# Feed-forward steps placed by a table, and the last weights loaded later and scaled once

## The diff under test

- `MOVED` gives the slots of moved steps for units 0, 1 and 2; `GU_STEPS` gives each column of gate and up its slot. Units 0 and 2 get single columns per slot in part or throughout.
- `xt2` of the first three units comes last in its slot.
- The output weights `wo`, the scales with `s3`, and `w3` are loaded in three steps behind items 8, 10 and 12; GpSimd multiplies `w3` by `s3` once, and the multiplication of each unit's output becomes a copy. The last unit has none: its moments and its subtraction read PSUM.
- In the slot of chunk 0's moments in the last unit, the masks go ahead of the moments.

```diff
--- before.py
+++ after.py
@@ -38,8 +38,10 @@
 LAG = 3
 FIRST_SLOT, BRANCH_SLOT, END_SLOT = -3, GU - 1, (U - 1) * ITEMS + LN3 + 1
 
-BESIDE_LAST = {H1: 19, H1 + 1: 20, H2: 24, H2 + 1: 26, W3: 28, LN3: 29}
-BEFORE_LAST = {W3: 29, LN3: 33}
+MOVED = {0: {H1: 20, H1 + 1: 21, H2: 22, H2 + 1: 23, W3: 29, LN3: 30},
+         1: {GU: 16, H1: 19, H1 + 1: 20, H2: 22, H2 + 1: 23, W3: 29, LN3: 33},
+         2: {GU: 16, H1: 19, H1 + 1: 20, H2: 24, H2 + 1: 24, W3: 26, LN3: 29}}
+GU_STEPS = [(0, 1, 2, 3), (0, 1, 1, 2), (0, 0, 1, 2), (0, 0, 1, 1)]
 CHUNK0_OF_LAST = {WO: 7, LN2A: 9, LN2B: 10, XT2: 13}
 LN_STEPS = {"ln1": 7, "ln2a": 8, "ln2b": 7, "ln3": 8}
 
@@ -53,11 +55,7 @@
             return FIRST_SLOT + 2 + max(0, (off - PROJ) // 2 - 1)
     if u == 1 and off in (LN1, XT, PROJ):
         off += 1
-    if u == U - 2:
-        off = BESIDE_LAST.get(off, off)
-    if u == U - 3:
-        off = BEFORE_LAST.get(off, off)
-    return u * ITEMS + off
+    return u * ITEMS + MOVED.get(u, {}).get(off, off)
 
 
 def chunks(u, n):
@@ -75,13 +73,13 @@
     out = []
     for u in reversed(range(U)):
         steps = [(kind, n, off) for kind, last in (("wo", WO), ("xt2", XT2)) for n, off in parts(u, last)]
-        steps += [("gu", m, GU + m // 2) for m in range(NM)]
         steps += [("h1", n, H1 + n) for n in range(2)] + [("h2", n, H2 + n) for n in range(2)]
         steps += [("w3", 0, W3), ("xt", 0, XT)]
         for g in range(NG):
             steps += [("qk", g, PROJ + 2 * g), ("kv", g, PROJ + 2 * g + 1)]
-        out += [(u, kind, n) for kind, n, off in steps if start_of(u, off) == slot]
-    return sorted(out, key=lambda f: f[1] == "xt")
+        steps = [(kind, n, start_of(u, off)) for kind, n, off in steps] + [("gu", m, start_of(u, GU) + GU_STEPS[u][m]) for m in range(NM)]
+        out += [(u, kind, n) for kind, n, at in steps if at == slot]
+    return sorted(out, key=lambda f: f[1] == "xt" or f[1] == "xt2" and f[0] < U - 1)
 
 
 F_BANKS, A_BANK, X_BANK, OT_BANK = 2, 2, 6, 7
@@ -202,7 +200,8 @@
         f_v = [b[:, 0:TU].rearrange("p (c d) -> p c d", c=NCU) for b in ps_f]
         f_2 = [b.rearrange("p (n t) -> p n t", n=2) for b in ps_f]
 
-        s_ident, s_table, s_scale, s_last = sem("ident_loaded"), sem("tables_loaded"), sem("scales_loaded"), sem("output_weights_loaded")
+        s_ident, s_table, s_scale, s_last = sem("ident_loaded"), sem("tables_loaded"), sem("scales_loaded"), sem("last_weights_loaded")
+        s_wo, s_w3s = sem("output_weights_loaded"), sem("last_weights_scaled")
         s_table2 = sem("late_tables_loaded")
         s_hi, s_split = sem("weights_hi"), sem("weights_split")
         s_x0, s_x1, s_xs = sem("x_of_unit0_loaded"), sem("x_of_unit1_loaded"), sem("x_loaded")
@@ -284,10 +283,13 @@
                     sp.dma_start(raw[n][1], raw[n][0]).then_inc(s_raw[n], 16)
                 if slot == 5:
                     sp.dma_start(x_all[:, 2:], x[:, 2:]).then_inc(s_xs, 16)
+            sp.wait_ge(s_pd, 8)
+            sp.dma_start(wo[:], w_o.rearrange("(g p) d -> p g d", p=P)).then_inc(s_wo, 16)
+            sp.wait_ge(s_pd, 10)
             sp.dma_start(scale[:], scales.rearrange("p (k m) -> p k m", k=4)).then_inc(s_scale, 16)
-            sp.dma_start(wo[:], w_o.rearrange("(g p) d -> p g d", p=P)).then_inc(s_last, 16)
+            sp.dma_start(s3[:], f_3).then_inc(s_last, 16)
+            sp.wait_ge(s_pd, 12)
             sp.dma_start(w3[:], w_3.rearrange("(m p) d -> p m d", p=P)).then_inc(s_last, 16)
-            sp.dma_start(s3[:], f_3).then_inc(s_last, 16)
             for u in range(U):
                 sp.wait_ge(s_ln["ln3"], LN_STEPS["ln3"] * (u + 1))
                 sp.dma_start(out[:, u], outt[:, u % 2]).then_inc(s_out[u % 2], 16)
@@ -453,7 +455,7 @@
                     m.then_inc(s_kv, 1)
                 elif kind == "wo":
                     if u == 0:
-                        pe.wait_ge(s_last, 16 * 3)
+                        pe.wait_ge(s_wo, 16)
                     pe.wait_ge(s_oc, ITEMS * u + NG * (n + 1) if u == U - 1 else ITEMS * (u + 1))
                     for c in range(NCU)[chunks(u, n)]:
                         for g in range(NG):
@@ -478,6 +480,8 @@
                                       start=(k == 0 and i == 0), stop=(k == NM - 1), low_zero=low_zero, skip_group_check=True)
                     m.then_inc(s, 1)
                 elif kind == "w3":
+                    if u == 0:
+                        pe.wait_ge(s_w3s, 1)
                     for k in range(NM):
                         pe.wait_ge(s_g2, NM * u + k + 1)
                         for c in range(NCU):
@@ -671,7 +675,7 @@
                         if start_of(u, off) == slot:
                             out.append(("ln2b", 2, u, n, chunks(u, n), x2[:, u], xn2))
                     if start_of(u, LN3) == slot:
-                        out.append(("ln3", 3, u, 0, both, outt[:, u % 2], outt[:, u % 2]))
+                        out.append(("ln3", 3, u, 0, both, f_v[fill_bank(u, "w3", 0)] if u == U - 1 else outt[:, u % 2], outt[:, u % 2]))
                 return out
 
             def moments(name, i, u, n, cs, src, dst):
@@ -683,7 +687,7 @@
                 elif name == "ln2b":
                     dve.wait_ge(s_ln["ln2a"], LN_STEPS["ln2a"] * (u + n + 1))
                 else:
-                    dve.wait_ge(s_w3c, u + 1)
+                    dve.wait_ge(s_w3 if u == U - 1 else s_w3c, u + 1)
                 for c in range(NCU)[cs]:
                     m = nc.vector.bn_stats(stats[:, i, c, :], src[:, c, :])
                 m.then_inc(s, 1)
@@ -714,6 +718,8 @@
                     dve.wait_ge(s_xt, u)
                 if u and name == "ln2b":
                     dve.wait_ge(s_xt2, u + n)
+                if u == U - 1 and name == "ln3":
+                    dve.wait_ge(s_out[u % 2], 16 * (u // 2))
                 for c in range(NCU)[cs]:
                     m = ts(dst[:, c, :], src[:, c, :], mv[:, i, c, 0:1], rstd[:, i, c:c + 1], ALU.subtract, ALU.mult)
                 m.then_inc(s, 1)
@@ -755,12 +761,12 @@
                     for k in (2 * n, 2 * n + 1):
                         low_of_value(gel, u, NM, k)
                 elif kind == "w3":
-                    if u == 0:
-                        dve.wait_ge(s_last, 16 * 3)
+                    if u == U - 1:
+                        return
                     dve.wait_ge(s_w3, u + 1)
                     if u >= 2:
                         dve.wait_ge(s_out[u % 2], 16 * (u // 2))
-                    tt(outt[:, u % 2], f_v[f], s3[:].unsqueeze(1).to_broadcast([P, NCU, D]), ALU.mult).then_inc(s_w3c, 1)
+                    nc.vector.tensor_copy(outt[:, u % 2], f_v[f]).then_inc(s_w3c, 1)
 
             def low_of_value(pair, u, first, k):
                 hi, lo = (y[:, k * TU:(k + 1) * TU] for y in pair)
@@ -776,13 +782,13 @@
             nc.vector.memset(ones[:], 1.0)
             nc.vector.memset(warm[:], 0.0).then_inc(s_set, 1)
             dve.wait_ge(s_set, 1)
-            chunk0_norm = start_of(U - 1, CHUNK0_OF_LAST[LN2B])
+            chunk0_first, chunk0_norm = (start_of(U - 1, CHUNK0_OF_LAST[ln]) for ln in (LN2A, LN2B))
             for slot in range(FIRST_SLOT, END_SLOT):
                 if slot == 0:
                     dve.wait_ge(s_table, 16)
                 i0, i1, i2 = (item(slot, lag) for lag in range(3))
                 for norm in norms(slot):
-                    if slot != 0:
+                    if slot not in (0, chunk0_first):
                         moments(*norm)
                 if slot == 1:
                     dve.wait_ge(s_table2, 16)
@@ -810,6 +816,8 @@
                     tt(wt[:, n % 2], w_v, lower, ALU.mult).then_inc(s_wt, 1)
                 if slot == 0:
                     low_half(3)
+                if slot == chunk0_first:
+                    moments(*norms(slot)[0])
                 if slot == start_of(U - 1, LN2A):
                     normalise(*norms(chunk0_norm)[0])
                 if slot == start_of(U - 1, LN2B):
@@ -875,6 +883,9 @@
                         c = (u % HALVES) * NCU
                         tt(kkv[:, u % 2, n, :, 0, :], kkv[:, u % 2, n, :, 1, :], kappa[:, c:c + NCU].unsqueeze(2).to_broadcast([P, NCU, P]),
                            ALU.mult).then_inc(s_kk, 1)
+                if slot == 16:
+                    pool.wait_ge(s_last, 16 * 2)
+                    tt(w3[:], w3[:], s3[:].unsqueeze(1).to_broadcast([P, NM, D]), ALU.mult).then_inc(s_w3s, 1)
                 if slot == 12:
                     pool.wait_ge(s_low, NRAW - NPROJ)
                     nc.gpsimd.tensor_reduce(flag[:], low_top[:], mybir.AxisListType.XYZWC, ALU.max).then_inc(s_flag, 1)
```

## What the kernel has to compute

```python
B, T, D, H, DK = 16, 512, 128, 16, 32; GAMMA = 0.99; D_HID = 512
# attention: a scan over time, per head
C_prev = GAMMA * C_QV
G    = GAMMA * G   + k_t (x) (k_t @ C_prev)
S_K  = GAMMA * S_K + k_t (x) k_t
C_QV = C_prev      + q_t (x) v_t
o_t  = q_t @ (S_K @ C_QV - G)
# feed-forward: t(x, w, s) = (x @ w.T) * s, ternary weights
h = silu(t(x, w1)) * t(x, w2)
h = gelu(t(h, h1)); h = gelu(t(h, h2)); return t(h, w3)
# the layer
x = x + layernorm(attention(layernorm(x)))
x = x + layernorm(ffn(layernorm(x)))
```

## Baseline

| | before |
|---|---|
| median of 3 runs | 196.84 us |
| profiled execution: time, span of its slowest core | 196.04 us, 194.3 us |
| spans of the eight cores | 191.3 to 194.3 us |
| granted clock of the slowest core | 0.990 |
| TensorE busy (matmuls) | 175.7 us, 90% |
| VectorE busy | 135.2 us, 70% |
| ScalarE busy | 104.1 us, 54% |
| GpSimd busy | 35.5 us, 18% |
| chain that ended last: TensorE, VectorE, issue, ScalarE | 74%, 11%, 5%, 4% |

### One profiled run, no edit

One profiled execution on the slowest core, in us unless ns is written; L12 is line 12 of the kernel. 1 busy time (PEld: TensorE's weight loads), 2 busy tenths in 40 slices (PEclk: granted clock), 3 DMA queues, 4 the chain that ended last, 5 costly groups with the idle time before them and its releaser, 6 DMA issues.

```text
span 194.3 us, 8422 instructions; the slowest of 8 cores (191.3 to 194.3 us)
## 1 busy us (share of the span) xinstructions
PE 175.7 (90%) x3604; PEld 149.3 (77%) x3604; DVE 135.2 (70%) x417; ACT 104.1 (54%) x260; POOL 35.5 (18%) x71
## 2 busy tenths in 40 slices
PE   7798999996999997999999999999999987898960
PEld 2277888885888686698989787888888767897960
DVE  0577577895768989855698469756696688884373
ACT  2264567765575565665453635865235654884620
POOL 0114112252132420101022221211220003101011
PEclk9999999999999999999999999999999999999996
DMA  4961442252000000000000000000000000000000
GB/s 73 254 187 54 88 116 78 61 164 72 3 3 7 3 3 5 0 3 2 3 5 3 3 3 27 3 3 5 3 3 3 5 3 0 3 2 27 3 29 32
DMA packets 4839, 6.55 MB, mean 34 GB/s; under 512 B 576, under 2 KB 2752, under 8 KB 4800
## 3 DMA queue, kind: packets, MB, share of 16 engines
q1 hardware_dynamic: 4800, 5.98, 11.7%
HBM read 5.45 MB, written 0.52 MB: 31 GB/s over the span
## 4 chain that ended last, share of the span: by engine, by line
PE 74%; DVE 11%; issue 5%; ACT 4%; DMA 2%; POOL 1%; POOLq 0%; DVEq 0%; ACTq 0%
PE ps L306 12%; PE ps L307 11%; PE ps L352 9%; PE ps L412 7%; PE ps L400 6%; PE ps L339 5%; PE ps L305 5%; PE ps L460 4%; PE ps L380 3%; PE ps L484 3%; DMA x_all<-x 2%; PE ps L371 2%; PE ps L387 1%; PE ps L356 1%; DVE wt L810 1%
## 5 line engine op out<-in xcount | busy, mean ns | idle before, releaser
L803 DVE TENSOR_TENSOR pm<-ps,table 128x512 f32<-128x512 f32 x32 | 22.0, 689 | 5.9 <-PE ps L412 5.0
L855 POOL TENSOR_TENSOR root<-ve,minus_half 128x2 f32<-128x2 f32 (+1 forms) x18 | 12.7, 704 | 68.1 <-DVE ve L700 43.3
L810 DVE TENSOR_TENSOR wt<-ps,table 128x512 f32<-128x512 f32 x32 | 21.8, 680 | 0.0
L352 PE MATMUL ps<-pm,kkv 128*32 128x128 f32 x512 | 20.6, 279 | 0.3 <-DVE pm L803 0.3
L876 POOL TENSOR_TENSOR kkv<-kkv,table 128x256 f32<-128x256 f32 x16 | 10.5, 654 | 47.2 <-ACT kkv L555 45.7
L618 ACT ACTIVATE pds<-ps 128x320 f32<-128x320 f32 (+1 forms) x32 | 13.5, 421 | 9.5 <-PE ps L356 6.0
L793 DVE TENSOR_TENSOR pds<-pds,table 128x128 f32<-128x128 f32 x32 | 9.4, 295 | 13.1 <-ACT pds L618 12.6
L400 PE MATMUL ps<-qs,kt 32*128 32x128 f32 x256 | 16.6, 321 | 1.7 <-issue 1.7
L555 ACT ACTIVATE kkv<-ps 128x512 f32<-128x512 f32 x16 | 9.6, 598 | 14.9 <-PE ps L307 14.9
L352 PEld LDWEIGHTS ps<-pm,kkv 128*32 128x32 f32 x512 | 12.0, 109 | 6.5 <-issue 5.6
L306 PE MATMUL ps<-gel_lo,wh_hi 128*128 128x256 f32 x64 | 15.5, 284 | 1.2 <-DVE gel_lo L768 1.1
(11 more groups left out here) (123 smaller groups left out, 504.7 us busy)
## 6 DMA issues: line engine op xcount, KB each, us to landing
kkv<-w_qk SPq DMA_DIRECT2D x2, 256.0 KB, 6.0
kkv<-w_kv SPq DMA_DIRECT2D x2, 256.0 KB, 6.6
gel<-w SPq DMA_DIRECT2D x2, 256.0 KB, 8.4
pre<-h SPq DMA_DIRECT2D x2, 256.0 KB, 3.3
oe<-h SPq DMA_DIRECT2D x2, 256.0 KB, 3.1
x<-h SPq DMA_DIRECT2D x2, 256.0 KB, 2.8
out<-outt SPq DMA_DIRECT2D x4, 128.0 KB, 1.8
table<-tables SPq DMA_DIRECT2D x1, 384.0 KB, 8.4
```

The lines of the kernel that those rows point to most:

```text
L352: m = mm(x_v[rows(h), cols(part)], kkv[:, b, g, cu, part, rows(h)], pm[:, n % 2, h, :], start=(c == 0 and part == 0), stop=True, skip_grou ...
L803: tt(pm[:, n % 2], a_v, lower, ALU.mult).then_inc(s_m, 1)
L810: tt(wt[:, n % 2], w_v, lower, ALU.mult).then_inc(s_wt, 1)
L855: tt(root[:, i, cs], ve[:, i, cs], minus_half[:, cs], ALU.pow).then_inc(s_root[name], 1)
```

## Expected

TensorE was taken as the bound, busy in 175.7 of 194.3 us. Gains of 2.2, 0.3, 0.5, 0.2 and 0.5 us sum to 3.7 us off 196.84, so 193.1 us, with 190.6 to 196.4 us as the range.

## On the chip

Faster: a run takes 3.5% less time than it did.

The kernel after takes 189.81 us (median, 189.12 to 190.84) beside 196.84 for the kernel before, a ratio of 0.9646 with a 95% interval of 0.96 to 0.9692: 3.5% faster, some 7.0 us. Of four executions of the kernel before one was in the slow state, 213.39 us, and stands in no comparison here; with it the median is 197.28. The predicted 193.1 us and the low end of the range, 190.6, both lie above it. Beside the kernels of the experiments the kernel before had medians of 196.09 and 196.48 us.

The account below looks back on a forecast made before the run.

Parts of the forecast that it names:

- spreading work that is already there can win no more than those gaps: Where the change acts, TensorE is nearly full; moved work can at most fill its gaps, about 6.5 us in all.
- a third: Share of TensorE's gaps between 65 and 180 us expected to be filled by single gate and up columns: 2.2 us.
- VectorE's mask and normalisation chain: Said to set the pace of the slots into which single columns put some 1.4 us of matmuls.
- The two banks: Feed-forward steps alternate between two PSUM banks; moved steps might wait 1 to 2 us in each of three units, giving 199 us.
- The last weights' loads: At 46.4 us TensorE stood 1.7 us beside the burst of weight loads; pacing the last ones was counted as 0.5 us.
- The last scaling pass: At the end, the 0.42 us pass scaling the last output goes with its hand-over, the subtraction reading PSUM: 0.5 us.
- the other unit's normalisation: At the end, the other unit's last matmuls move ahead, so its normalisation no longer delays the last one: 0.2 us.
- The last mask first: In the last unit, the mask ahead of chunk 0's moments removes about 0.7 of TensorE's 0.94 us wait; 0.3 us newly counted.

## Looking back

### Why the prediction was wrong

The forecast was a fall of 3.7 us, to 193.1; the kernel went from 196.84 to 189.81 us, some 7.0 us by the ratio of 0.9646. Its direction was right and its size was not.

- **The main cause of the measured gain is the placement of the feed-forward steps**, which ends nearly all of TensorE's waits for the bank of a third fill in a slot. (A slot is one round of the attention with the dense steps behind it, its fills; two PSUM banks serve the fills in turn.) The placement alone, on the kernel before, took 191.03 us beside 196.09. The whole change with two columns of gate and up per slot put back took 195.61 us, no gain at all.
- **Step that failed: "spreading work that is already there can win no more than those gaps", of which "a third", 2.2 us, would be filled.** The placement alone was worth 4.1 us (2.8 to 5.5). From one slot's score matmuls to the next slot's, TensorE's steps of slots 15 to 30 fell from 79.30 to 73.63 us, of which 1.8 is work moved past them: 3.9 us won. The gaps that the profile shows in them went nearly whole, from 2.62 to 0.22 us, and not by a third. They had also cost more than they show: the step with the gap of 1.07 us took 5.45 us, and 4.07 with as many matmuls and no gap, 1.38 less. A slot without a third fill had no such room: 1.8 us of matmuls made one 1.75 us longer.
- **The reason given for the gaps was wrong too.** The prediction saw VectorE's mask and normalisation chain as what set the pace of those slots. The row at the gap says what ended it: in slot 15 TensorE stood 1.07 us until VectorE had emptied the projection's bank, because a third fill in the slot came round to the first one's bank. With the three slots' matmul count restored in the new placement by repeating one column's matmuls, but without the further fill, slots 15, 16 and 24 took 4.07, 4.42 and 4.55 us; with pairs of columns they had taken 5.45, 5.27 and 5.05, 2.7 us more in all. In slot 22, with the same three fills, the last product `w3` as the third made it 6.37 us and the transpose `xt2` as the third 5.63. VectorE's masks do matter, but as what stands ahead of the emptying in its order. The part of the second column's own work on ScalarE and VectorE was not separated from the bank in slots 16 and 24.
- **The two banks were named in the prediction as a danger of the change, to 199 us; they were a cost of the kernel before.** After it, TensorE's waits in slots 15 to 30 come to 0.22 us. One new wait, of 0.56 us, stands in the end, where unit 2's `h1` waits for a low half of its input.
- **The last weights' loads were counted 0.5 us; all but the placement and the last mask's place, together, took 194.64 us beside 196.09,** a ratio of 0.9952, 0.9 us (0.3 to 1.6). The step from VectorE's 9th to its 10th score mask, 3.67 to 5.79 us over the cores before, became 3.66 or 3.67 on all. It is worth most where a core had stood longest: 2.1 us on the slowest core of before.
- **The last scaling pass, counted 0.5 us, and 0.2 us for the other unit's normalisation, were too high.** From VectorE's first reading of the last output in PSUM to the end of its last addition, core 1 took 3.94 us before (185.35 to 189.29) and 3.62 after (179.32 to 182.94), 0.3 us less: the pass of 0.42 and its hand-over are gone, and the two subtractions that now read PSUM take 0.73 instead of 0.60 us. Without the placement, the end had 41.60 us beside 41.80 on the best cores, and 41.60 to 41.99 beside 41.80 to 42.28 over those whose clock didn't drop. The 0.2 us has no run of its own.
- **The last mask first, counted as 0.3 us of gain, is a cost.** With the moments first again, the best core's stretch from the last score mask to the end was 1.0 us shorter (43.34 to 42.34) and the median core's 0.85. The wait of 0.94 us for the mask was real, but the swap puts VectorE's own wait for GpSimd's root, 0.76 us, on the path. The kernel's time, 189.80 us without the swap, doesn't resolve it.

The parts add up within their intervals: 4.1 us for the placement and 0.9 for the rest make 5.0, beside 7.0 us (6.1 to 7.9 by the interval of the ratio) for the whole. In the profiled executions they add up better: the median core's span was 192.1 us, 188.2 with the placement alone, 191.3 without it, and 187.35 with both, so 3.9 and 0.8 beside 4.8. TensorE's steps, which hold to a few hundredths from core to core, carry the reading better than the times do.

### What to carry to other kernels

When results leave through a ring of n banks, count how many fills one slot sends through it. The fill that comes round to the slot's first bank waits for its emptying, with everything queued ahead of it on the emptying engine, unless enough work lies between: here two columns behind a projection stood 1.07 us, and a transpose behind half of `h2` not at all. Moving such a fill a slot later, or a long one ahead of it, can be worth far more than its matmuls. Where no fill waited, moving work won nothing.

To compare two placements, cut the traces at an instruction of the engine that bounds the kernel. Cut at another engine's, the step over slot 30 grew by 0.91 us where TensorE's own grew by 1.75, and that looks like room that isn't there.

Before swapping two blocks on one engine, look at what the engine waits for inside them: a block with a round trip to another engine wants independent work behind its request, not in front of it.

### What the runs showed of the hardware

A gap in TensorE's row cost more than its length: 1.07 us shown, 1.38 us by the steps with equal matmuls. TensorE's steps from slot to slot agreed across the eight cores to 0.03 us in nearly all of slots 15 to 30, though the cores' spans in one execution differed by 3 us. What differed between cores was the start (12.11 to 14.16 us to the first mask after), the step beside the burst of weight loads, the end, and single stretches of some 3.4 us at a granted clock of 0.50, TensorE's lower level: from 15.6 us on core 3 of the kernel before, from 15.4 us on core 4 of the kernel after, and near 160 us on four cores of the kernel with the paced loads and without the placement, whose ends were 1.1 to 1.8 us longer than the others'.
